# A gated cross-attention layer on one core: the third row sum placed behind the first value remainders, the last batch in the common order, and two blocks of the output projection split beside the last softmax

### What does this kernel compute?

```python
def attn(query, value, wq, wk, wv, wo):        # query (8, 56, 512), value (8, 1500, 512)
    q = (query @ wq).reshape(b, tq, 32, 128) * (1.0 / sqrt(128))
    k = repeat((value @ wk).reshape(b, tk, 8, 128), 4, axis=2)
    v = repeat((value @ wv).reshape(b, tk, 8, 128), 4, axis=2)
    scores = einsum('bqhd,bkhd->bhqk', q, k)
    probs = softmax(scores, axis=-1)
    return einsum('bhqk,bkhd->bqhd', probs, v).reshape(b, tq, 4096) @ wo
x = x + tanh(g_xattn) * attn(layernorm(x), ctx, wq, wk, wv, wo)
x = x + tanh(g_ffn) * ffn(layernorm(x))        # silu(gate) * up, then down, each with a rank-2 addition
```

### What was edited?

In each value pass the row sum is issued behind the third value remainder, and the six steps that follow it (L832 to L868) move two chunks later. In the last batch the values of the last two heads are projected before the last scores, as in all other batches, in the ring of four banks. The high and low parts of the weight blocks 0 and 1 of the output projection and of the outputs that they multiply are made during the last value pass and the last softmax; the remainder of outputs 0 is taken by GpSimd. Block 0 goes tile by tile, and each pair of its banks waits for its own third of the last subtraction. The remainder of the small matrix `a13` moves behind the splits of the output projection. Left out below: renamed arguments and the declaration of the semaphore `ot0_ready`.

```diff
...
-                    sp.wait_ge(ot_ready, k - 1)
+                    if k == 2:
+                        sp.wait_ge(ot0_ready, 1)
+                    else:
+                        sp.wait_ge(ot_ready, k - 2)
                     sp.dma_start(qo[:, head_cols(k - 2)], o_dram[:, head_cols(k - 2)]).then_inc(o_loaded[k - 2], 16)
...
                     if p == 3 and then == LAST:
-                        lo_part(L_WO, SLOT[L_WO], W4, wo_hi[0], wo_lo[0])
-                    if p == 3 and then == LAST:
                         add_w(s - 1)
...
                         lo_part(L_SWITCH + 1 + PARTS, SLOT[L_SWITCH + 1 + PARTS], W4, wv_hi[:, :], wv_lo[:, :])
-                    if p != 2 or then != LAST:
+                    if p == 2 and then == LAST:
+                        pool.wait_ge(ot_hi_ready, 1)
+                        nc.gpsimd.tensor_tensor(ot_lo[0], qo[:, head_cols(0)], ot_hi[0].bitcast(F32),
+                                                ALU.subtract).then_inc(ot0_ready, 1)
+                        for k in range(2):
+                            lo_part(L_WO + k, SLOT[L_WO + k], W4, wo_hi[k], wo_lo[k])
+                    else:
                         add_w(s)
...
             each_step(pool, body)
-            for k in range(1, NG4):
+            for k in range(2, NG4):
                 lo_part(L_WO + k, SLOT[L_WO + k], W4, wo_hi[k % 2], wo_lo[k % 2])
...
                     if p % 2 == 1:
-                        if p == 1 or then != LAST:
-                            take_w(s)
+                        take_w(s)
                         continue
-                    if p == 2 and then == LAST:
-                        break
                     if p == 2 and then == NEXT_GROUP:
...
                         v_hi_use(it * 2 + p // 2, c)
-                        if p == 0 or c % CPP != CPP - 1:
+                        if p == 2 and then == LAST:
+                            if c == 3:
+                                split_out(0)
+                            elif c in (8, 11):
+                                hi_part(L_WO + c // 11, W4, wo_hi[c // 11])
+                        if p == 0 or c % CPP != CPP - 1 or then == LAST:
                             continue
...
                         hi_part(L_SWITCH + 1 + PARTS, W4, wv_hi[:, :])
+                    if p == 2 and then == LAST:
+                        break
                     take_w(s)
...
                     return
-                s, v = it * PAIRS + 3, it * 2 + 1
-                act.wait_ge(w_done, s - 1)
-                split_out(0)
-                for c in range(NCH):
-                    v_hi_use(v, c, V_LATE)
-                    if c in (6, 7):
-                        exp_use(s, c - 6)
-                    elif c == 8:
-                        hi_part(L_WO, W4, wo_hi[0])
-                    elif c == 9:
-                        exp_use(s, 2)
+                s = it * PAIRS + 3
+                act.wait_ge(w_done, s)
+                split_out(1)
                 take_w(s - 1)
                 for j in range(KUSES):
+                    exp_use(s, j)
                     probs_hi(s, j)
                 take_w(s, LAST_BANK)
-                hi_part(L_WO + 1, W4, wo_hi[1])
...
-            for k in range(1, NG4):
-                if k >= 2:
-                    act.wait_ge(blk_used, k - 1)
-                    hi_part(L_WO + k, W4, wo_hi[k % 2])
+            for k in range(2, NG4):
+                act.wait_ge(blk_used, k - 1)
+                hi_part(L_WO + k, W4, wo_hi[k % 2])
                 if k < 4:
...
                 k_lo_use(s + 1, 2)
-                row_sum(s, 0)
...
-            def values(v):
-
-                between = {3: sums_turn, 4: sums_quads, 5: sums_gather, 6: sums_rows, 7: sums_invert, 8: sums_spread}
+            def values(v, s):
+
+                between = {5: sums_turn, 6: sums_quads, 7: sums_gather, 8: sums_rows, 9: sums_invert, 10: sums_spread}
                 for c in range(NCH):
                     v_lo_use(v, c)
-                    if c in between:
+                    if c == 2:
+                        row_sum(s, 0)
+                    elif c in between:
                         between[c](v)
...
                         spread_max(s + 1)
+                        if p == 2 and then == LAST:
+                            break
                         out_use(s, b, p, it * 2 + p // 2)
...
                     softmax_long(s + 1)
-                    if then == LAST:
-                        break
-                    values(it * 2 + (p + 1) // 2)
+                    values(it * 2 + (p + 1) // 2, s + 1)
                     out_use(s, b, p, it * 2 + (p + 1) // 2)
...
                     return
-                s, v = it * PAIRS + 3, it * 2 + 1
-                for step in (sums_turn, sums_quads, sums_gather, sums_rows, sums_invert, sums_spread):
-                    step(v)
-                max_use(s)
-                out_use(s - 2, b, 1, v)
-                for c in range(NCH):
-                    v_lo_use(v, c, V_LATE)
-                    if c == 2:
-                        spread_max(s)
-                    elif c in (5, 6, 7):
-                        dve.wait_ge(p_lo_done, (s - 1) * KUSES + (c - 4))
-                        subtract(s, c - 5)
-                split_out(0)
-                out_use(s - 1, b, 2, v)
+                s, n = it * PAIRS + 3, it * 2 + 2
+                for j in range(KUSES):
+                    dve.wait_ge(p_lo_done, (s - 1) * KUSES + (j + 1))
+                    subtract(s, j)
+                out_use(s - 1, b, 2, n - 1)
+                split_out(1)
                 row_sum(s, 1)
                 for step in (sums_turn, sums_quads, sums_gather, sums_rows, sums_invert, sums_spread):
-                    step(v + 1, 1)
-                out_use(s, b, 3, v + 1)
+                    step(n, 1)
+                out_use(s, b, 3, n)
...
             softmax_long(0)
-            values(0)
+            values(0, 0)
             each_step(dve, body)
...
+            for k in range(2, NG4):
+                split_out(k)
             dve.wait_ge(a_hi, 1)
...
                                     ALU.subtract).then_inc(a_ready, 1)
-            for k in range(1, NG4):
-                split_out(k)
...
-            def v_use(v, i2, c):
-
-                ring = V_BANKS if v is not None else V_LATE
+            def v_use(i2, c):
+
                 i = slice(c % CPP * CH, (c % CPP + 1) * CH)
                 n = slice(i2 * VW, (i2 + 1) * VW)
-                dst = banks[0:CH, ring[c % len(ring)], 0:VW]
+                dst = banks[0:CH, V_BANKS[c % len(V_BANKS)], 0:VW]
                 for f in range(NF):
...
                         pe.wait_ge(v_done, v * NCH + (c - 3))
-                    v_use(v, i2, c)
-
-            def late_values(v):
-
-                for c in range(NCH):
-                    if c >= 2:
-                        pe.wait_ge(v_done, v * NCH + (c - 1))
-                    v_use(None, 1, c)
+                    v_use(i2, c)
...
                 pe.wait_ge(split_done, L_WO + k + 1)
-                pe.wait_ge(ot_ready, k + 1)
-                for j in range(HEADS4):
-                    for t in range(NT):
+                if k > 0:
+                    pe.wait_ge(ot_ready, k)
+                else:
+                    pe.wait_ge(ot0_ready, 1)
+                for t in range(NT):
+                    if k == 0 and t % BANKC == 0:
+                        pe.wait_ge(sub_done, STEPS * KUSES - 2 + t // BANKC)
+                    for j in range(HEADS4):
                         ins = project(k, j, t)
...
                         k_use(s + 1, (p + 1) % PAIRS, q)
-                    if p == 2 and then == LAST:
-                        break
                     if p % 2 == 0:
...
                     weigh(s, p)
+                    if p == 2 and then == LAST:
+                        break
                 if then != LAST:
                     return
-                s, v = it * PAIRS + 3, it * 2 + 1
-                scores(s, 3, s - 1, None)
-                late_values(v)
-                pe.wait_ge(v_done, v * NCH + NCH)
-                weigh(s - 1, 2)
-                pe.wait_ge(sub_done, STEPS * KUSES)
                 project_all(0)
-                weigh(s, 3, LAST_BANK)
+                weigh(it * PAIRS + 3, 3, LAST_BANK)
...
             pe.wait_ge(split_done, L_WO + NG4)
-            pe.wait_ge(ot_ready, NG4)
+            pe.wait_ge(ot_ready, NG4 - 1)
             for t in range(NT):
...
```

More of the change, by code:

```diff
@@ L7 @@
-import itertools
 from contextlib import ExitStack
@@ L70 @@
 W_BANK, LAST_BANK = 7, 6
-V_LATE = (6, 7)
 V_BANKS = (2, 3, 4, 5)
@@ L188, in flamingo_kernel @@
         pt_hi, pt_lo = pt_both[:, :, 0:R], pt_both[:, :, R:2 * R]
-        cols = iter(itertools.accumulate((NCH * R, RB, RB, QUADS * RB, 2 * RB, 2 * RB, QUADS * 2 * RB)))
-        at = next(cols)
```

(12 more changed lines are left out.)

### What did one profiled run look like?

One profiled execution on the slowest core, in us unless ns is written; L12 is line 12 of the kernel. 1 busy time (PEld: TensorE's weight loads), 2 busy tenths in 40 slices (PEclk: granted clock), 3 DMA queues, 4 the chain that ended last, 5 costly groups with the idle time before them and its releaser, 6 DMA issues.

```text
span 1902.4 us, 31672 instructions
## 1 busy us (share of the span) xinstructions
PE 1816.3 (95%) x11796; PEld 1650.0 (87%) x11796; DVE 1386.9 (73%) x2405; ACT 858.7 (45%) x1310; POOL 827.0 (43%) x456
## 2 busy tenths in 40 slices
PE   7999999999999999998999999999999999986988
PEld 6889999999999999997899999999999999975755
DVE  2258788787878787877687787878787878775455
ACT  3435454454535354544454444545354545442332
POOL 3325354453525363636353443525263535224452
PEclk9999999999999999999999999999999999998989
DMA  4610101010101010112121010101010101003310
GB/s 162 221 44 23 44 22 43 5 60 0 65 0 65 0 65 0 54 50 104 52 93 44 21 44 0 65 0 65 0 65 0 65 0 66 1 1 125 120 33 20
DMA packets 21616, 90.44 MB, mean 48 GB/s; under 512 B 2938, under 2 KB 2938, under 8 KB 19012
## 3 DMA queue, kind: packets, MB, share of 16 engines
q1 hardware_dynamic: 21572, 89.83, 13.6%
HBM read 81.56 MB, written 8.26 MB: 47 GB/s over the span
## 4 chain that ended last, share of the span: by engine, by line
PE 61%; DVE 15%; issue 11%; ACT 9%; POOL 2%; DMA 1%; DVEq 0%; SPq 0%; ACTq 0%
PE banks L1033 18%; PE banks L1034 18%; PE banks L1035 18%; ACT p_sb L590 5%; PE banks L1131 5%; DVE mx L789 5%; ACT k_hi L564 2%; PE banks L1133 2%; DVE p_sb L819 2%; DVE p_sb L801 1%; DVE rs L826 1%; DVE p_sb L805 1%; POOL cx_lo L427 1%; DVE p_sb L797 1%; DVE v_lo L781 1%
## 5 line engine op out<-in xcount | busy, mean ns | idle before, releaser
L458 POOL TENSOR_TENSOR pt<-p_sb,pt 125x896 fp32r<-125x896 f32 x192 | 417.2, 2173 | 337.2 <-ACT pt L595 337.2
L1033 PE MATMUL banks<-wv_hi,cx_hi 128*125 128x256 f32 x1536 | 434.9, 283 | 37.3 <-DVE v_lo L781 37.3
L1034 PE MATMUL banks<-wv_lo,cx_hi 128*125 128x256 f32 x1536 | 431.4, 281 | 0.0
L1035 PE MATMUL banks<-wv_hi,cx_lo 128*125 128x256 f32 x1536 | 430.5, 280 | 0.0
L1033 PE MATMUL banks<-cx_hi,wk_hi 128*128 128x500 f32 (+1 forms) x832 | 327.8, 394 | 7.1 <-ACT w_sb L584 4.0
L1034 PE MATMUL banks<-cx_lo,wk_hi 128*128 128x500 f32 (+1 forms) x832 | 326.0, 392 | 0.0
L1035 PE MATMUL banks<-cx_hi,wk_lo 128*128 128x500 f32 (+1 forms) x832 | 325.7, 391 | 0.0
L1033 PEld LDWEIGHTS banks<-wv_hi,cx_hi 128*125 128x125 f32 x1536 | 285.9, 186 | 45.6 <-DVE v_lo L781 44.5
L427 POOL TENSOR_TENSOR cx_lo<-stage,cx_hi 128x1000 fp32r<-128x1000 f32 (+2 forms) x105 | 268.4, 2572 | 103.0 <-ACT cx_hi L524 94.9
L1034 PEld LDWEIGHTS banks<-wv_lo,cx_hi 128*125 128x125 f32 x1536 | 285.6, 186 | 1.3
L1035 PEld LDWEIGHTS banks<-wv_hi,cx_lo 128*125 128x125 f32 x1536 | 285.6, 186 | 0.0
(11 more groups left out here) (142 smaller groups left out, 3482.5 us busy)
## 6 DMA issues: line engine op xcount, KB each, us to landing
stage<-ctx SPq DMA_DIRECT2D x96, 500.0 KB, 4.3
stage<-wq SPq DMA_DIRECT2D x8, 1024.0 KB
stage<-wo SPq DMA_DIRECT2D x8, 1024.0 KB
q_dram<-qo SPq DMA_DIRECT2D x4, 896.0 KB, 7.6
o_dram<-qo SPq DMA_DIRECT2D x4, 896.0 KB, 3.5
qo<-q_dram SPq DMA_DIRECT2D x4, 896.0 KB, 4.6
qo<-o_dram SPq DMA_DIRECT2D x4, 896.0 KB, 5.8
stage<-wk SPq DMA_DIRECT2D x2, 1024.0 KB
```

The lines of the kernel that those rows point to most:

```text
L458: nc.gpsimd.tensor_tensor(third_of(pt_lo, j), third(j), third_of(pt_hi, j).bitcast(F32), ALU.subtract).then_inc(p_lo_done, 1)
L1033: nc.tensor.matmul(dst, ah, bh, start=first, stop=False)
L1034: nc.tensor.matmul(dst, ah, bl, start=False, stop=False)
L1035: return nc.tensor.matmul(dst, al, bh, start=False, stop=last)
```

### What were the times without the change?

| what | before |
|---|---|
| time, median of 3 runs (lowest to highest) | 1906.9 us (1900.25 to 1910.77) |
| the profiled execution, its own time | 1904.41 us |
| its span in the trace | 1902.4 us |
| TensorE matmul busy | 1816.3 us (95%) |
| VectorE busy | 1386.9 us (73%) |
| ScalarE busy | 858.7 us (45%) |
| GpSimd busy | 827.0 us (43%) |
| TensorE waits for VectorE's value remainders (L781) | 37.3 us, 35 times, longest 7.6 us |

### What was predicted before the run?

The prediction took TensorE to bound the kernel nearly everywhere the change acts. About 17 us from the loop and 22 us from the end gave 1906.9 - 39 = 1868 us, range 1857 to 1885 us.

### What happened to the run time?

Slower: a run takes 1.7% more time than it did.

| what | before | after |
|---|---|---|
| time, median (lowest to highest) | 1908.14 us (1900.25 to 1910.77) | 1940.06 us (1937.13 to 1943.77) |
| ratio after / before, 95% interval | | 1.0169 [1.0145, 1.0193] |
| span of the profiled execution | 1902.4 us | 1935.1 us |
| TensorE matmul busy | 1816.3 us | 1844.1 us |
| VectorE busy | 1386.9 us | 1454.5 us |

The change made the kernel slower, by 1.7%. TensorE does the same 11,796 matmuls, yet is busy for 27.8 us longer, and idle for 4.9 us longer (91.0 against 86.1 us of the span).

The account below looks back on a forecast made before the run.

Parts of the forecast that it names:

- The loop gives about 17 us: Value passes in the loop: 13 us from passes without context splits plus 4 us from the others, at most 27 us.
- TensorE's wait for the first remainder: Loop: TensorE waits for VectorE's first value remainder behind the row sum, 27.4 us over 31 passes, 0.88 us each.
- The step that failed: Loop: the wait disappears without context splits, 13 us; with them it partly shifts to the fourth remainder, gaining 4 us.
- The way to the slower side: Loop: row sum moves the stop to chunk 7, 2.95 us in 32 passes, 94 us added, about 1952 us; slower 0.03.
- The end gives 22 us: Kernel end: some 19 us of TensorE's 23.5 us idle time come back, plus about 3 us of slow clock.
- the new wait for the first third of the last subtraction: Kernel end: last weighing and block 0 cover the last softmax, leaving about 4 us of new wait.
- The sum of 39 us: Whole kernel: 17 us from the loop and 22 us from the end, taking 1906.9 us to 1868 us.

### Why was the prediction wrong?

The main cause of the slowdown: the change moved the row sum behind the third value remainder and the six small steps after it two chunks later, and so put the four gather copies of the row sums into a stretch in which GpSimd runs five context remainders without a pause. These copies, from SBUF to SBUF on VectorE, stood still until GpSimd paused: 8.6 us instead of 3.4 us in every second value pass. The remainders of the last chunks queued behind them, TensorE stopped in the scores for 2.95 us (in most of these passes for another 0.45 us), and then ran at 1.2 GHz for some 3 to 7 us. With only these four copies written as one-element reductions, which took 0.66 us beside the same GpSimd work, the changed kernel took 1867.63 us instead of 1940.06 us; with the copies kept and GpSimd's stream put off until VectorE was past them it took 1886.08 us. Both sides of the collision were thus tried.

- *"The loop gives about 17 us": wrong as measured, about right without the collision.* With only the new order of the last batch and of the output projection, and the row sum and its steps where they stood before, the kernel took 1890.38 us. The moved row sum adds 1940.06 - 1890.38 = 50 us to that as it was written (the kernel before measured 1908.14 and 1906.42 us beside the two), and takes 1890.38 - 1867.63 = 23 us from it with the reductions, of which by the traces some 4 us fall into the end. TensorE's wait for the first remainder, 27.4 us in the loop, did go.
- *The step that failed* is the sentence that TensorE's stop would disappear in passes without context splits and shift "in part to the fourth remainder" in the others, where a quarter of the gain was still counted. In those others it came back larger and elsewhere, as 2.95 and 0.45 us in the scores, behind the copies. The step followed the row sum and ScalarE only, and took the small steps behind the row sum as having a fixed length wherever they stand. The trace of before showed that they have not: the four copies took 0.68 us in one pass and 3.44 us in the next, in step with GpSimd's context remainders. The prediction does not use that row, and no term of its sum asked what runs on GpSimd where the steps would go. The shift to the fourth remainder was not seen either: with the reductions the value remainders cost 1.9 us in the whole loop.
- *The way to the slower side was named with another mechanism.* It said that the row sum would move the stop to chunk 7, at 2.95 us in every pass, 1952 us in all. The time came near that figure, 1940 us, but the row sum was not what stopped TensorE: it stands at the same new place in the kernel of 1867.63 us. The stop follows the copies: in the last of these passes, at 1643 us, they took 6.34 us instead of 8.6 us, and TensorE stopped for 0.68 us instead of 2.95 us. That the row sum is 2.95 us long too is chance.
- *"The end gives 22 us": right in kind, 16 us measured* (1906.42 - 1890.38, with the new end alone). By the traces, from the first value copy of the last batch (at 1633.59, 1633.79 and 1686.13 us) to the end of the span it is 268.8 us before, 251.1 us with the new end alone and 249.0 us in the changed kernel, so 18 and 20 us less (with the reductions, from 1618.04 us, it is 247.1 us). The term that was too small is the new wait for the first third of the last subtraction, put at 4 us: with the new end alone it is 8.29 us. There a product of two SBUF tensors stood for 6.92 us instead of 0.38 us ahead of the last maximum, while GpSimd split two blocks of output weights. In the changed kernel a broadcast copy (8.60 us instead of 0.39 us) stands there; TensorE stopped for 5.37 us behind it and 2.35 us for the subtraction. That this is the same collision in another place is read from the rows; no run took GpSimd's work away from there.
- *The clock was left out of the loop.* In the changed kernel's span of 1935.1 us TensorE is busy for 1844.1 us, against 1810.7 us for the same matmuls with the reductions: 33.4 us of the 70.0 us between the two spans is slower matmuls, and the other 36.6 us idle time. The stops of mostly 0.55 to 0.95 us in the loop of the kernel before left the clock at 1.00; those of 2.95 us did not, with a second one behind them or without.
- *The sum of 39 us* is what the changed kernel gives with the reductions, 1906.42 - 1867.63 = 38.8 us. That it fits so closely is in part luck: against the kernel with the new end alone, the loop gave more than forecast and the end less.

The Trainium skill states the rule that was missing, in "SBUF — State Buffer", under "Who interferes with whom": VectorE and GpSimd share a pair of SBUF ports as an exclusive lock, copies can take it, operations with two SBUF inputs need it against a GpSimd instruction that reads SBUF, and on trn2 reductions never do. The traces agree in each: the copies took 8.6 instead of 0.68 us, the product of two SBUF tensors 6.92 instead of 0.38 us, the reductions 0.66 us beside the same GpSimd work, and the value remainders, with one input in PSUM, 0.38 to 0.43 us throughout.

That ScalarE now feeds GpSimd without the pauses of 0.40 and 0.50 us because TensorE no longer stops at chunk 4 fits the rows, but no run separates it from the later place of the copies; which of the two lengthened the blocking from 3.4 to 8.6 us stays open. Nor did a run move the row sum and leave the six steps behind it at their old chunks.

### What carries over to other kernels?

Before a small VectorE step is moved, look at what GpSimd does where it will land, and compare the step's duration between passes in which GpSimd is busy and idle: a copy of 0.16 us that now and then takes microseconds is waiting, and its wait can last until GpSimd's next pause. A wait that costs nothing today is not harmless. Here it was 3.4 us in every second pass; taken away from the kernel before, by the same reductions, it left the time at 1904.95 us against 1906.42 us. It turns into TensorE's stop, and then into a slow clock, as soon as something that TensorE needs stands behind it. Where such a step must stay beside GpSimd's work, write it in a form that is not held up, as the reduction over one element was here.

### What did the runs show of the hardware?

- The blocking need not end with the GpSimd instruction that runs when the copy comes. In the changed kernel the first of the four copies took 5.96 us in the pass shown, and 6.04 us at the longest, where the five GpSimd instructions took 2.33 us each (11.67 / 5): it was not let in where one follows another directly, at 1333.7 and 1336.0 us, but in the pause of 0.36 us at 1338.3 us, in which two more copies ran as well. In the kernel before, the first copy did get in between two GpSimd instructions that follow each other directly, at 1290.8 us, and the second one waited for the pause. What decides it stays open. The rows: the first copy of the changed kernel, the first two of the kernel before, and the GpSimd instructions beside those two:

```profile
1332.37 5.96 DVE L844 COPY p_sb<-p_sb 32x14 f32<-32x14 f32 x1
...
1290.04 0.77 DVE L844 COPY p_sb<-p_sb 32x14 f32<-32x14 f32 x1
1290.82 2.30 DVE L844 COPY p_sb<-p_sb 32x14 f32<-32x14 f32 x1
...
1288.40 2.39 POOL L427 TENSOR_TENSOR cx_lo<-stage,cx_hi 128x1000 fp32r<-128x1000 f32 x1
1290.71 2.39 POOL L427 TENSOR_TENSOR cx_lo<-stage,cx_hi 128x1000 fp32r<-128x1000 f32 x1
```

- A cross-partition copy of 14 elements was no slower as a reduction over one element even without GpSimd beside it: a median of 0.155 us, where the copies have 0.163 us.
- After a stop of 2.95 us TensorE's clock did not always fall at once. In the passes at 1341 and 1133 us six score matmuls first ran at 2.4 GHz, up to the second stop, and only those after it at 1.2 GHz, for about 3 us in the one and 7 us in the other; in the pass at 605 us the first matmuls after the stop already took 0.41 to 0.43 us.
